# A transformer pair on one core: where the first block's rows join the second block's output

**Profiler page.** One profiled execution on the slowest core, in us unless ns is written; L12 is line 12 of the kernel. 1 busy time (PEld: TensorE's weight loads), 2 busy tenths in 40 slices (PEclk: granted clock), 3 DMA queues, 4 the chain that ended last, 5 costly groups with the idle time before them and its releaser, 6 DMA issues. The chain is left out here.

```text
span 1571.9 us, 37812 instructions
## 1 busy us (share of the span) xinstructions
PE 1317.8 (84%) x13575; PEld 993.8 (63%) x13575; DVE 1307.0 (83%) x2878; ACT 887.1 (56%) x1651; POOL 174.0 (11%) x110
## 2 busy tenths in 40 slices
PE   2689979999999999999969999327777776788887
PEld 1566756777777777777757777225444444566666
DVE  4776539999999999999968898378788883899996
ACT  1575338877777777777747777202122111667664
POOL 2410000100000000000022222200000000211221
PEclk9899989999999999999979999659799999899998
DMA  8000013344344433344413554622222001011110
GB/s 242 1 1 1 7 35 105 119 127 119 119 115 122 122 121 118 123 118 122 120 28 109 158 154 137 234 93 84 84 84 84 31 30 64 27 61 60 60 60 21
DMA packets 122266, 142.31 MB, mean 91 GB/s; under 512 B 8768, under 2 KB 78752, under 8 KB 121120
## 3 DMA queue, kind: packets, MB, share of 16 engines
q1 hardware_dynamic: 117712, 134.52, 28.2%
q10 hardware_dynamic: 4432, 6.08, 1.1%
HBM read 106.49 MB, written 34.08 MB: 89 GB/s over the span
## 5 line engine op out<-in xcount | busy, mean ns | idle before, releaser
L1215 ACT ACTIVATE glu_a<-moe_a,b1s 128x512 f32<-128x512 f32 x256 | 176.1, 688 | 121.0 <-DVE a_lo L1292 67.1
L1268 DVE TENSOR_TENSOR glu_a<-glu_a,gate_row 128x512 f32<-128x512 f32 x256 | 174.6, 682 | 0.0
L1113 PE MATMUL moe_a<-x_hi,w_hi 128*128 128x512 f32 x256 | 129.5, 506 | 5.2 <-DVE w_lo L1277 5.2
L1292 DVE TENSOR_TENSOR a_lo<-glu_a,a_hi 128x512 fp32r<-128x512 f32 x192 | 130.8, 682 | 1.4 <-PE moe_y L1143 1.4
L1191 ACT ACTIVATE a_hi<-glu_a 128x512 fp32r<-128x512 f32 x192 | 120.5, 627 | 2.2 <-DVE glu_a L1268 2.0
L1114 PE MATMUL moe_a<-x_lo,w_hi 128*128 128x512 f32 x256 | 100.8, 394 | 0.0
L1115 PE MATMUL moe_a<-x_hi,w_lo 128*128 128x512 f32 x256 | 100.7, 393 | 0.0
L1115 PE MATMUL moe_b<-x_hi,w_lo 128*128 128x512 f32 x256 | 100.5, 392 | 0.0
L1114 PE MATMUL moe_b<-x_lo,w_hi 128*128 128x512 f32 x256 | 100.4, 392 | 0.0
L1260 DVE SCALAR_TENSOR_TENSOR glu_a<-glu_a,keyT 128x512 f32<-128x512 f32 x128 | 100.2, 783 | 0.1
L1113 PE MATMUL moe_b<-x_hi,w_hi 128*128 128x512 f32 x256 | 100.3, 392 | 0.0
(11 more groups left out here) (284 smaller groups left out, 3329.6 us busy)
## 6 DMA issues: line engine op xcount, KB each, us to landing
gate_row<-gate_scratch SPq DMA_DIRECT2D x256, 256.0 KB, 3.2
kq_in<-kq_scratch SPq DMA_DIRECT2D x8, 1024.0 KB, 7.6
acc<-in_L_attn_inputs SPq DMA_DIRECT2D x8, 512.0 KB, 10.6
kq_scratch<-q_out SPq DMA_DIRECT2D x16, 256.0 KB, 2.9
xq_scratch<-qT SPq DMA_DIRECT2D x16, 256.0 KB, 2.0
v_scratch<-v_out SPq DMA_DIRECT2D x16, 256.0 KB, 2.3
k_scratch<-k_out SPq DMA_DIRECT2D x16, 256.0 KB, 2.8
k_rows_scratch<-k_rows SPq DMA_DIRECT2D x16, 256.0 KB, 3.2
```

The lines of the kernel that those rows point to most:

```text
L1113: pe.matmul(bank[:, :], w1_hi[:, e, s, :], hi, start=True, stop=False)
L1215: act.activation(glu_a[e % 4][:, :], ps_a[u][:, :], ACT.Gelu_apprx_sigmoid, bias=w["b1"][:, 0, e:e + 1]).then_inc(a_glu, 1)
L1268: dve.tensor_tensor(a, a, gate_row[e % 4][:, :], ALU.mult).then_inc(weighted, 1)
L1292: dve.tensor_tensor(a_lo[i % 2][:, :], glu_a[e % 4][:, :], a_hi[i % 3][:, :], ALU.subtract)\
```

**Old kernel.**

- time, median of 3 runs: 1572.5 us (1570.75 to 1573.77)
- the profiled execution's own time (its span): 1571.9 us
- busy: PE, DVE, ACT, POOL: 84%, 83%, 56%, 11%
- 1420 to 1540 us (finishing stage, per 20 us): DVE busy: 19.21 to 19.63 us
- the same, PE busy, granted clock: 16.06 to 18.61 us, 0.91 to 1.00
- the same, ACT busy, POOL busy: 13.16 to 15.21 us, 2.89 to 5.79 us
- the same, DMA share: 0.12 to 0.26
- 1560 to 1572 us: PE busy, granted clock: 7.90 us, 0.75
- identity products of `fin_f` from 1400 us on (L2106): 102 instructions, 20.9 us
- `o_inv` on POOL from 1400 us on (L2057): 12 instructions, mean 2894 ns

**Reference program.**

```python
x = L0_attn_inputs                                  # (8, 1024, 128) f32: 8192 rows
xn = _layernorm(x)
x = x + _L0_attn_ref(xn, ...) + _L0_ffn_ref(xn, ...)    # first block: pattention + 16 experts, top 4
xn = _layernorm(x)
x = x + _L1_attn_ref(xn, ...) + _L1_ffn_ref(xn, ...)    # second block
return x

def _L1_attn_ref(x, ...):      # q, k, v: convolution of 4 taps and silu; beta; delta rule in chunks
    ...
    o = o * rsqrt(mean(o * o, axis=-1) + EPS) * rms_w   # 4 heads of 32
    return o.reshape(B, L, 128) @ Wo

def _L1_ffn_ref(x, w_gate, w_up, w_down):               # I = 352
    gate, y = fp4_linear(x, w_gate), fp4_linear(x, w_up)
    return fp4_linear(silu(gate) * y, w_down)           # fp4_linear rounds both operands to FP4 in blocks of 16
```

**Modification.** The rows of `acc` are stored to the output, tile by tile, by SyncE's queue in `project_pass`, and the stage's end waits for these stores. In `finish_pass` the identity product is gone, so `fin_f` holds only the second block's sums. `result` goes to the output by a transfer that adds to what is there (`accum_op=ALU.add`), issued by GpSimd, not SyncE, behind `invert_o` of the next tile. The wait for the stores moves to GpSimd too.

```diff
@@ -184,6 +184,11 @@
 def broadcast_rows(ap, rows):
 
     return ap.rearrange("(a n) -> a n", a=1).to_broadcast([rows, ap.shape[0]])
+
+
+def rows_of(out):
+
+    return out.rearrange("b s d -> (b s) d").rearrange("(j p) d -> p j d", p=P)
 
 
 def two_blocks_kernel(nc, x, key, value, norm_scale, wg, bg, w1, b1, w2, b2,
@@ -273,9 +278,9 @@
                 tokens_pass(nc, w, f)
             experts_pass(nc, w, f)
         early.close()
-        project_pass(nc, w, kept)
+        project_pass(nc, w, kept, rows_of(out))
         delta_pass(nc, w, kept)
-        finish_pass(nc, w, kept, out)
+        finish_pass(nc, w, kept, rows_of(out))
 
 
 def setup_pass(nc, w, x, key, value, norm_scale, wg, bg, w1, b1, w2, b2,
@@ -1340,7 +1345,7 @@
                 tiles(step, tail, dve)
 
 
-def project_pass(nc, w, kept):
+def project_pass(nc, w, kept, out_rows):
 
     with ExitStack() as ctx:
         def sb(name, shape, dt=F32):
@@ -1386,6 +1391,7 @@
         out_ready, stored = sem("prj_out_ready"), [sem(f"prj_stored{i}") for i in range(2)]
         query_stored = [sem(f"query_stored{i}") for i in range(2)]
         no_past, past = sem("no_past"), sem("past")
+        rows_stored = sem("first_block_stored")
         acc = w["acc"]
         conv_hi, conv_lo, wb_hi, wb_lo = w["conv_hi"], w["conv_lo"], w["wb_hi"], w["wb_lo"]
         last_columns = slice(SUBS * (TILES - 1), NSUB)
@@ -1647,7 +1653,12 @@
                     sp.dma_start(tile_of(kept["kq"][:, :, 1, :], t, u), by_group(q_out[u][:, :]))\
                       .then_inc(query_stored[u], 16)
 
-                sweep(sp, TILES, [(1, store_query), (1, store_q), (2, store)])
+                def store_first_block(t, u):
+                    rows = bass.ds(SUBS * t, SUBS)
+                    sp.dma_start(out_rows[:, rows, :], acc[:, rows, :]).then_inc(rows_stored, 16)
+
+                sweep(sp, TILES, [(0, store_first_block), (1, store_query), (1, store_q), (2, store)])
+                sp.wait_ge(rows_stored, 16 * TILES)
                 for u in range(2):
                     sp.wait_ge(q_stored[u], 16 * TILES // 2)
                     sp.wait_ge(stored[u], 64 * TILES // 2)
@@ -1999,7 +2010,7 @@
                     scan(g)
 
 
-def finish_pass(nc, w, kept, out):
+def finish_pass(nc, w, kept, out_rows):
 
     with ExitStack() as ctx:
         def sb(name, shape, dt=F32):
@@ -2038,7 +2049,6 @@
         h_chain, h_ready, h_turned, h_copied = sem("h_chain"), sem("h_ready"), sem("h_turned"), sem("h_copied")
         down, final, stored = sem("ffn_down"), sem("final"), [sem(f"fin_stored{i}") for i in range(2)]
         round_chain = sem("h_round_chain")
-        acc = w["acc"]
 
         def half(a, h):
             return a[:, 2 * h:2 * h + 2, :]
@@ -2056,7 +2066,14 @@
                     pool.wait_ge(o_chain, 3 * t + 2)
                     pool.tensor_tensor(inv[:, :], m2[:, :], w["minus_half"][:, 0:1].to_broadcast([P, NT]), ALU.pow).then_inc(inverted, 1)
 
-                sweep(pool, TILES, [(1, invert_o)])
+                def add_to_out(t, u):
+                    pool.wait_ge(final, t + 1)
+                    pool.dma_start(out_rows[:, bass.ds(SUBS * t, SUBS), :], result[u][:, :, :],
+                                   accum_op=ALU.add).then_inc(stored[u], 16)
+
+                sweep(pool, TILES, [(1, invert_o), (2, add_to_out)])
+                for u in range(2):
+                    pool.wait_ge(stored[u], 16 * TILES // 2)
 
             @block.sync
             def _(sp):
@@ -2067,14 +2084,7 @@
                     wait_free(sp, up, t, SUBS)
                     sp.dma_start(x_in[u][:, :], kept["xq"][:, cols]).then_inc(x_loaded[u], 16)
 
-                def store(t, u):
-                    sp.wait_ge(final, t + 1)
-                    sp.dma_start(out.rearrange("b s d -> (b s) d").rearrange("(j p) d -> p j d", p=P)
-                                 [:, bass.ds(SUBS * t, SUBS), :], result[u][:, :, :]).then_inc(stored[u], 16)
-
-                sweep(sp, TILES, [(0, load), (2, store)])
-                for u in range(2):
-                    sp.wait_ge(stored[u], 16 * TILES // 2)
+                sweep(sp, TILES, [(0, load)])
 
             @block.tensor
             def _(pe):
@@ -2103,10 +2113,7 @@
                     if not (isinstance(t, int) and t == 0):
                         pe.wait_ge(final, t)
                     for j in range(SUBS):
-                        pe.matmul(ps_f[:, j, :], w["ident"][:, :],
-                                  acc[:, bass.ds(SUBS * t + j, 1), :].rearrange("p a d -> p (a d)"),
-                                  start=True, stop=False)
-                        pe.matmul(ps_f[:, j, :], oN[u][:, P * j:P * j + P], w["wo"][:, :], start=False, stop=False)
+                        pe.matmul(ps_f[:, j, :], oN[u][:, P * j:P * j + P], w["wo"][:, :], start=True, stop=False)
                         for c, (at, n) in enumerate(FCH):
                             mm = pe.matmul(ps_f[:, j, :], hT[c][0:n, P * j:P * j + P], w["wd"][0:n, c, :],
                                            start=False, stop=(c == 2))
```

**Estimate beforehand.** VectorE was taken to bound the finishing stage's steady part, leaving only the tail to change: 1572.5 - 1.1 (identity products) + 3.6 (adding transfer) = 1575.0 us, range 1571 to 1581 us.

**Outcome.** The kernel needs nearly the same time, 0.25% more.

| | before | changed |
|---|---|---|
| median of 20 runs | 1574.58 us (1569.19 to 1580.12) | 1578.1 us (1574.63 to 1584.16) |
| ratio | | 1.0025, 95% interval 1.0014 to 1.0037 |
| span of the profiled execution | 1571.9 us | 1574.3 us |
| GpSimd busy | 11% | 12% |

The account below looks back on a forecast made before the run.

Parts of the forecast that it names:

- the last adding transfer: End of the finishing stage: GpSimd's adding transfer takes 5 to 7 us in place of 2.6, so 3.6 us more.
- The tail's saving: Last tile: its identity products lie on the chain; 1.1 us of their 1.6 us counted as saved.
- The steady part: Finishing stage: VectorE bounds it, so removing about 1.6 us of TensorE per tile only lengthens TensorE's wait.
- The figure of 1.6 us per tile: Finishing stage: TensorE's time for the identity products, claimed as about 1.6 us per tile.
- The lower clock: Finishing stage: longer TensorE gaps lower its clock, VectorE waits about 0.5 us per tile: 1583 us; slower by over 0.2% 0.40.
- GpSimd's transfer program: Finishing stage: only a descriptor build above about 7.5 us would delay the inverse VectorE waits on; thought shorter.
- The 16 stores added to the projecting stage: Projecting stage: 256 KB each, issued ahead of other stores and landing long before the wait; counted as 0 us.
- TensorE's wait of 1.7 us per tile: Finishing stage: TensorE stood still 12.2 us over 100 us for VectorE's hidden rows, so it already waits.

**Why the prediction was right.**

The forecast was 1575.0 us, no change that counts, 2.5 us above the 1572.5 us known then. Measured was 1578.1 us against 1574.58 us: 1.0025. The time is in the range given (1571 to 1581 us), though the kernel before was itself 2.1 us slower in these runs; of the 2.5 us forecast for the change, 3.5 us came (2.2 to 5.8 us by the interval). The ratio lies a little beyond the 0.2% that parted "no change" (chance 0.53) from slower (0.40).

**The main cause is the last adding transfer.** After the last copy of a result the changed kernel needs 6.9 us to its end, the kernel before 2.6 us; in second profiles 6.7 and 2.7 us. With only the last tile put back to the identity product and the plain store the tail is 2.9 us and the ratio 1.0004 (0.9986 to 1.0022), though the other fifteen tiles still use adding transfers. That interval touches the changed kernel's (1.0014 to 1.0037); what makes the case is that the tail went back with it. The lengthening, 6.87 - 2.63 = 4.2 us, falls into three parts (rounded, they add to 4.3):

- 0.5 us: GpSimd starts its transfer 0.5 us after the copy's end, SyncE almost at once (0.02 us). The forecast read the kernel before otherwise: it put 0.4 us ahead of the plain store's issue. They lie behind its landing, and the sum of 2.6 us is the same.
- 2.5 us: from issue to landing 4.7 us, not 2.2 us. In it is GpSimd's program of 1.30 us. A plain copy by GpSimd lands in 2.6 us, so about 2.2 us come with the adding, 0.5 us of it in the longer program (1.32 in place of 0.79 us). The Trainium skill, page "DMA: Bandwidth & Descriptors", section "Anatomy of one DMA — SWDGE (gpsimd) path", gives about 2.0 us plus bytes/436e3, which is an estimate of 2.6 us for these 256 KB; the plain copy agrees, and the adding one, 4.8 us, does not follow it.
- 1.3 us: from the landing to the end 1.7 us, not 0.4 us. With GpSimd waiting for SyncE's plain stores it stayed 0.4 to 0.5 us; with SyncE waiting for GpSimd's transfers it was 1.0 us. It comes with GpSimd's transfers; what it is stays open.

The forecast had 3.6 us for this, without a row for the price, from an estimate of 5 to 7 us in place of 2.6 us, whose middle gives 3.4 us: right in kind and 0.4 to 0.6 us short by the two pairs of profiles. It was an estimate that held, not a reading.

**The tail's saving.** The forecast counted 1.1 us for the identity products of the last tile, by the clock that the first profile showed there: half of the full one until the middle of these products. With that clock the products of the last tile took 6.71 us before and 5.69 us after, 1.0 us. But from the first product that turns (transposes) the hidden rows of the last tile to the last copy's end only 0.6 us was saved (10.5 to 9.9 us), and a second profile of the kernel before, with a higher clock there, took 8.9 us. Like compared with like, the saving is 0.6 us at the low clock and 0.9 us at the high one (8.9 us against 8.0 us in the kernel without identity products and with plain stores, whose ratio of 0.9999, 0.9982 to 1.0016, is too wide to show it). Across the two clocks it can turn into a loss of 1.0 us. Which clock comes is settled before the last tile's transfer is issued, so it is not that transfer's doing; whether the transfers of the tiles before make the low clock likelier stays open. Both misses go the same way: 4.2 - 0.6 = 3.6 us in place of the forecast 2.5 us, beside the 3.5 us measured.

**The steady part.** The forecast was that VectorE bounds it and that removing TensorE's work only lengthens TensorE's wait. The time says so: from the first to the last turning of hidden rows it takes 206.9 and 207.2 us before and 207.5 us changed. But the wait grew only from 12.2 to 15.0 us in seven tiles. The rest of the freed time went with a lower clock: granted 0.91 to 1.00 before, 0.83 to 0.91 changed, and 0.85 to 0.89 with the identity product alone removed. One profile of the kernel with only the last tile put back had the same steady part at 0.91 to 1.00; there the wait was 21.0 us, and the stage took 207.4 us, no less and no more. The figure of 1.6 us per tile was also too high: it added busy times that overlap. By their starts the products follow at 0.22 us a subtile, 0.9 us a tile at the full clock.

**What was feared and did not happen.** The lower clock did not make VectorE wait. GpSimd's transfer program (1.30 to 1.52 us) fitted between its inverses, on which VectorE waited no longer than before. The 16 stores added to the projecting stage alone gave 1.0002.

**One step was too easy.** TensorE's wait of 1.7 us per tile was read as room. With 1.8 us of products added per tile the stage took 1.0 us more per tile, and VectorE waited for ScalarE's copies. Only about 0.8 us was room. It did not matter for a change that takes work away.

**What to carry to other kernels.**

Moving a sum into the transfer of the result takes work from an engine but makes the last transfer longer, and here only the last one counted. So leave the last tile as it is, and do the others that way only if the engine that is relieved sets the pace. Here it did not, since VectorE was full, and fifteen tiles done that way gained nothing (1.0004); a kernel in which they would gain was not run. What the tail offered was elsewhere: its products that did not need the late operand went ahead of the wait for it, which gave 0.9973 (0.9958 to 0.9987), by a shorter chain and by a TensorE that waited 1.0 us, not 3.8 or 5.4 us, and kept its clock.

**What the runs showed of the hardware.**

- An adding transfer of 256 KB from SBUF to DRAM landed 4.8 us after its issue, a plain one by GpSimd 2.6 us, a plain one by SyncE 2.2 us. GpSimd's program took 1.32 us for the adding one and 0.79 us for the plain one; half the size, adding, still took 1.2 us.
- The DMA engines worked about 2.6 us on the adding transfer and 1.0 us on SyncE's plain store, both in 528 packets; GpSimd's plain copy had 80.
- After the last landing of a transfer by GpSimd the span went on for 1.0 to 2.2 us (five profiles), of one by SyncE for 0.4 to 0.7 us, with either engine waiting.
- GpSimd's programs took 1.30 to 1.52 us in all 16 tiles, 15 of them beside a VectorE that was busy 97% of the time. The Trainium skill, page "SBUF — State Buffer", section "Who interferes with whom", says that some VectorE operations can keep GpSimd from writing descriptors; nothing of that size is seen here, where VectorE's work is mostly sums and products of two tensors.
- TensorE's granted clock fell when products were taken out of a stage that VectorE bounds: from 0.91 to 1.00 down to 0.85 to 0.89 in its stretches, and from 0.936 to 0.928 over the whole execution, in the means of 35 and 12 runs. It did not in every execution: one profile without identity products in fifteen tiles stayed at 0.91 to 1.00. The stage took the same time either way. In the last tile the clock stayed full where a wait of 3.8 or 5.4 us was cut to 1.0 us. The Trainium skill, page "TensorE: Matmul & The Clock Gate", section "What's actually happening", says that the low clock is the default and that activity lifts it; the means agree.
